# A mixture-of-experts kernel with interleaved slots in each pair of pages, two PSUM banks for turned tokens, and gathers with other waits

### What does this kernel compute?

```python
xn = layernorm(x)
# attention over channels, for each batch
q, k, v = xn @ Wq, xn @ Wk, xn @ Wv
s = (softmax(q.T @ k / sqrt(8)) @ v.T).T @ Wo
# mixture of experts, for each token
scores = softmax(xn @ gate_weight.T)            # 32 experts in 8 groups
masked = scores of the 3 groups with the highest maximum, else 0
w, idx = top_k(masked, 6);  w = w / (w.sum() + 1e-20)
y = sum over the 6 chosen e of w_e * ((silu(xn @ w1[e].T) * (xn @ w3[e].T)) @ w2[e].T)
shared = (silu(xn @ sw1.T) * (xn @ sw3.T)) @ sw2.T
out = x + s * silu(y + shared)
```

### What was edited?

A pair of pages has 256 consecutive slots. Before, the first 128 rows of the pair are its first page and the next 128 its second. After, they alternate: row 2i is slot i of the first page, and row 2i + 1 slot i of the second. A pair's load and store then move one piece of 2 KB for each partition instead of two of 1 KB, and VectorE computes the new slot numbers of a batch with five more instructions. Turned tokens alternate between PSUM banks 0 and 1, and the transposes wait for the low part of two pairs before. The sums trail by 24 pairs instead of 26, and the gathers wait for counts that TensorE reaches two pairs sooner. The gathers no longer carry a bound for their indices. TensorE leaves out the last page of the last pair, which never holds a token.

```diff
-BEHIND = 4 * DEEP + 2
+BEHIND = 4 * DEEP
+LAST_PAGES = 1
...
+def pages_in(p):
+    return LAST_PAGES if p == PAIRS - 1 else 2
...
+        in_order, in_page, page_odd = (sb(n, [P, BATCH_ROWS], I32) for n in ("in_order", "in_page", "page_odd"))
...
             def rows_of_pair(p):
-                return slots_d[p * (2 * P):(p + 1) * (2 * P), :].rearrange("(h p) c -> p h c", p=P)
+                return slots_d[p * (2 * P):(p + 1) * (2 * P), :].rearrange("(p h) c -> p (h c)", p=P)
...
-                sp.dma_start(slot[:, 2 * k:2 * k + 2, :], rows_of_pair(p)).then_inc(s_slot[k], 16)
+                sp.dma_start(slot[:, 2 * k:2 * k + 2, :].rearrange("p h c -> p (h c)"), rows_of_pair(p)).then_inc(s_slot[k], 16)
...
-                sp.dma_start(rows_of_pair(p), y_e[:, p % DEEP, :].rearrange("p (h c) -> p h c", h=2)).then_inc(
-                    s_store[p % DEEP], 16)
+                sp.dma_start(rows_of_pair(p), y_e[:, p % DEEP, :]).then_inc(s_store[p % DEEP], 16)
...
-                ahead = at // 2 + 20
+                ahead = at // 2 + 18
                 if at % 2 == 0:
                     pool.wait_ge(s_eab_ps, min(ahead + 1, PAIRS))
                 else:
                     pool.wait_ge(s_ehT_ps, min(ahead, PAIRS))
                 pool.indirect_dma_start(gath[:, at % GATH_RING, :], None, slots_d[:, :],
-                                        bass.IndirectOffsetOnAxis(ap=slot_at[:, rank_of(at):rank_of(at) + 1], axis=0),
-                                        bounds_check=SLOTS - 1, oob_is_err=False).then_inc(s_gath[at % GATH_RING], 16)
+                                        bass.IndirectOffsetOnAxis(ap=slot_at[:, rank_of(at):rank_of(at) + 1], axis=0)
+                                        ).then_inc(s_gath[at % GATH_RING], 16)
...
-                act.activation(xT[p % 2][:, 0].rearrange("p h c n -> p (h c n)"), ps[:, 0, :], ACT.Copy,
+                act.activation(xT[p % 2][:, 0].rearrange("p h c n -> p (h c n)"), ps[:, p % 2, :], ACT.Copy,
                                scale=X_UP).then_inc(s_eThi, 1)
...
             def turn_rows(p):
-                if p >= 1:
-                    pe.wait_ge(s_eT, p)
+                if p >= 2:
+                    pe.wait_ge(s_eT, p - 1)
                 pe.wait_ge(s_slot[p % DEEP], p // DEEP * 16 + 16)
-                for h in range(2):
+                for h in range(pages_in(p)):
                     for c in range(HC):
-                        mm = pe.transpose(ps[:, 0, (h * HC + c) * P:(h * HC + c + 1) * P],
+                        mm = pe.transpose(ps[:, p % 2, (h * HC + c) * P:(h * HC + c + 1) * P],
                                           slot[:, 2 * (p % DEEP) + h, c * P:(c + 1) * P], ident[:])
                 mm.then_inc(s_eT_ps, 1)
...
-                for h in range(2):
+                for h in range(pages_in(p)):
...
-                dve.tensor_scalar(slot_at[:, b * BATCH_ROWS:(b + 1) * BATCH_ROWS].rearrange("p (t k) -> p t k", k=TOP_K),
-                                  top8[:, :, 0:TOP_K], -1.0, None, ALU.add).then_inc(s_slots, 1)
+                then(dve.tensor_scalar(in_order[:].rearrange("p (t k) -> p t k", k=TOP_K), top8[:, :, 0:TOP_K], -1.0, None,
+                                       ALU.add))
+                dve.tensor_scalar(in_page[:], in_order[:], P - 1, 1, ALU.bitwise_and, ALU.logical_shift_left)
+                then(dve.tensor_scalar(page_odd[:], in_order[:], 7, 1, ALU.logical_shift_right, ALU.bitwise_and))
+                dve.tensor_tensor(in_page[:], in_page[:], page_odd[:], ALU.bitwise_or)
+                then(dve.tensor_scalar(in_order[:], in_order[:], -2 * P, None, ALU.bitwise_and))
+                dve.tensor_tensor(slot_at[:, b * BATCH_ROWS:(b + 1) * BATCH_ROWS], in_order[:], in_page[:],
+                                  ALU.bitwise_or).then_inc(s_slots, 1)
...
             def low_rows(p):
                 dve.wait_ge(s_eThi, p + 1)
-                dve.scalar_tensor_tensor(xT[p % 2][:, 1].rearrange("p h c n -> p (h c n)"), ps[:, 0, :], X_UP,
+                dve.scalar_tensor_tensor(xT[p % 2][:, 1].rearrange("p h c n -> p (h c n)"), ps[:, p % 2, :], X_UP,
                                          xT[p % 2][:, 0].rearrange("p h c n -> p (h c n)"),
                                          ALU.mult, ALU.subtract).then_inc(s_eT, 1)
```

### What did one profiled run look like?

One profiled execution on the slowest core, in us unless ns is written; L12 is line 12 of the kernel. 1 busy time (PEld: TensorE's weight loads), 2 busy tenths in 40 slices (PEclk: granted clock), 3 DMA queues, 4 the chain that ended last, 5 costly groups with the idle time before them and its releaser, 6 DMA issues.

```text
span 731.4 us, 14022 instructions
## 1 busy us (share of the span) xinstructions
PE 559.4 (76%) x3756; PEld 454.3 (62%) x3756; DVE 498.4 (68%) x1460; ACT 356.2 (49%) x730; POOL 393.7 (54%) x401
## 2 busy tenths in 40 slices
PE   8768878868886875709999877878877878777960
PEld 6456657656655663508997666767666667666740
DVE  7956888668867766905554677757776766776765
ACT  4525554546454524406665455545455545455531
POOL 1275667756775766730005655555655555656563
PEclk9988998979797988859999999999999989999995
DMA  9999585848663534453668888878888878888864
GB/s 330 412 392 394 200 322 183 320 156 321 220 246 107 181 116 157 145 129 116 208 203 248 253 250 274 254 232 276 270 251 267 257 242 241 268 252 271 257 193 146
DMA packets 128713, 174.78 MB, mean 239 GB/s; under 512 B 12290, under 2 KB 113410, under 8 KB 127746
## 3 DMA queue, kind: packets, MB, share of 16 engines
q1 hardware_dynamic: 104706, 108.29, 44.5%
q0 software_dynamic: 18432, 50.36, 22.5%
q10 hardware_dynamic: 5504, 15.24, 5.5%
HBM read 81.56 MB, written 92.27 MB: 238 GB/s over the span
## 4 chain that ended last, share of the span: by engine, by line
PE 45%; DVE 14%; issue 14%; ACT 10%; another core or an unknown queue 8%; POOL 7%; DMA 2%; ACTq 0%; SPq 0%; POOLq 0%; DVEq 0%
PE ps L765 17%; PE ps L753 8%; POOL slots_d L433 7%; PE ps L785 6%; PE ps L670 4%; PE ps L654 3%; PE ps L775 3%; PE ps L662 3%; DVE work L1056 2%; ACT work L582 2%; ACT early L611 2%; DVE acc L1039 1%; DVE w_all L964 1%; ACT work L604 1%
## 5 line engine op out<-in xcount | busy, mean ns | idle before, releaser
L451 POOL DMA_INDIRECT early<-slots_d,slot_at x192 | 200.1, 1042 | 204.0 <-PE ps L775 126.9
L433 POOL DMA_INDIRECT slots_d<-early,slot_at x192 | 191.5, 998 | 124.8 <-issue 50.0
L765 PE MATMUL ps<-w_all,work 128*128 x1344 | 172.0, 279 | 0.0
L765 PEld LDWEIGHTS ps<-w_all,work 128*128 128x128 f16 x1344 | 131.3, 100 | 20.2 <-issue 1.5
L1056 DVE SCALAR_TENSOR_TENSOR work<-ps,work 128x512 f16<-128x512 f32 x112 | 77.1, 688 | 88.8 <-ACT work L582 79.5
L753 PE MATMUL ps<-ident,work 128*128 128x128 f32 x448 | 73.3, 288 | 78.7 <-issue 39.5
L753 PEld LDWEIGHTS ps<-ident,work 128*128 128x128 f32 x448 | 51.3, 145 | 97.2 <-issue 48.2
L611 ACT ACTIVATE early<-ps 128x512 f32<-128x512 f32 x112 | 67.4, 602 | 66.6 <-remote 41.6
L785 PE MATMUL ps<-w_all,work 128*128 x672 | 94.4, 278 | 3.6 <-issue 3.6
L582 ACT ACTIVATE work<-ps 128x512 f16<-128x512 f32 x112 | 67.2, 600 | 48.7 <-PE ps L753 28.7
L589 ACT ACTIVATE work<-ps 128x256 f32<-128x256 f32 x112 | 43.2, 385 | 78.7 <-PE ps L765 68.5
(11 more groups left out here) (147 smaller groups left out, 746.6 us busy)
## 6 DMA issues: line engine op xcount, KB each, us to landing
work<-slots_d SPq DMA_DIRECT2D x112, 256.0 KB
slots_d<-early SPq DMA_DIRECT2D x112, 256.0 KB
slots_d<-pad SPq DMA_DIRECT2D x7, 3072.0 KB
w_all<-in_wexp ACTq DMA_DIRECT2D x7, 1536.0 KB
slots_d<-work SPq DMA_DIRECT2D x1, 5120.0 KB, 19.2
s_all<-in_x SPq DMA_DIRECT2D x8, 512.0 KB, 6.1
ysh_d<-work ACTq DMA_DIRECT2D x8, 512.0 KB
early<-ysh_d SPq DMA_DIRECT2D x32, 128.0 KB
```

Source lines behind the costliest of these rows:

```text
L433: pool.indirect_dma_start(slots_d[:, :], bass.IndirectOffsetOnAxis(ap=slot_at[:, at:at + 1], axis=0), xn[b % XN_RING][:, t, :], None).then ...
L451: pool.indirect_dma_start(gath[:, at % GATH_RING, :], None, slots_d[:, :], bass.IndirectOffsetOnAxis(ap=slot_at[:, rank_of(at):rank_of(at) ...
L765: mm = pe.matmul(ps[:, 2 + p % 2, h * 2 * I:(h + 1) * 2 * I], xT[p % 2][:, x_low, h, k, :], w16[:, bass.ds(at + (w_low * WEXP + k * 2 * I) ...
```

### How long did it take before?

| | |
|---|---|
| time, median of 3 runs | 732.16 us (725.69 to 738.03) |
| profiled execution | 733.45 us, span 731.4 us, mean granted clock 0.907 |
| busy share of the span | PE 76%, DVE 68%, PEld 62%, POOL 54%, ACT 49% |
| DMA | 174.78 MB in 128,713 packets, mean 239 GB/s |
| hardware queue of SyncE (q1) | 104,706 packets, 108.29 MB, 44.5% of 16 engines' span |
| software queue of the scatters and gathers (q0) | 18,432 packets, 50.36 MB, 22.5% |

### What happened to the run time?

Slower: a run takes 2.2% more time than it did.

The changed kernel takes 748.24 us (median of 10 runs, 739.48 to 751.47) against 732.39 us before (10 runs, 725.69 to 738.66): a ratio of 1.0222 with a 95% interval of 1.0169 to 1.0274. It is slower, by 2.2%, where 708 us had been forecast; whether by more than 2% the interval leaves open. The profiled execution took 746.89 us, with a span of 745.1 us and a mean granted clock of 0.892 (0.907 before).

The account below looks back on a forecast made before the run. Under the gathers, late transfers on DMA engines 0.85 busy were held to feed the chain that slows TensorE's pairs. 732 less 12 (packets), 14 (second bank) and 4 (end), plus 5 (routing), gave 707, so 708 us, between 692 and 725.

Parts of the forecast that it names:

- The rival that was named: Under the gathers: stores land late for sooner gathers, VectorE's sums stall each pair by 0.2 us; 755 us, chance 0.06.
- something outside the engines: ScalarE's eviction under the gathers: its 25.4 us of waits were read as waiting for a store six pairs old.
- Packets: Slot loads and stores: half the packets, 24.1 to 22.3 us of DMA time a pair, 0.13 us a pair, 12 us.
- the step from DMA time to pace: Pairs under the gathers: 4% less DMA time a pair was taken as 0.13 us a pair over 92 pairs.
- Second bank: Row transposes on TensorE: moved ahead of a wait of 0.46 us, gaining 0.15 us a pair, 14 us.
- a third of the wait: Transposes' wait of 0.46 us: a third gained, 0.15 us a pair; waiting in a hidden stage or for stores keeps the rest.
- Routing: Five more small VectorE instructions for each of eight batches: 19 us if all on the path, 5 us taken as cost.
- The end: Kernel's end: two pairs fewer of sums, some finishing and half a pair less on TensorE, about 4 us gained.

### Why was the prediction wrong?

The forecast was 708 us, faster with a chance of 0.68; measured were 748.24 us, 2.2% slower than before.

- **Main cause.** Each gather waits until TensorE has reached a certain pair. These counts were set two pairs sooner, and the forecast priced this only as a gain at the end; a loss of over 2% had a chance of 0.06. With nothing but these counts put back, the changed kernel took 717.68 us, 0.9835 of the kernel before. So this one number turned a gain of 1.7% into a loss of 2.2%, about 30 us. With the sums' place put back as well (718.38 us), TensorE, from 335 us to its last matmul, was idle 57.2 us instead of 71.7 and busy 302.3 us instead of 322.8. Before, a gather was let go by TensorE's count, in step with the pairs. With the sooner count it waits for something else, in the changed kernel for the store of a pair to land (91.6 us of GpSimd's waits in 300 us), and so goes at any point of a pair's work, and in runs of up to seven back to back. While GpSimd issues such a run, what waits for TensorE starts late: in the timeline an eviction waited 4.67 us for products whose records ended before it began to wait, and TensorE's semaphore for them rose only 0.08 us before it started. TensorE then ran dry for 4.85 us, and its granted clock was 0.50 from 506 to 510 us.
- **That long runs do this** was shown apart from stores: with the counts late and the gathers let go six at a time, the kernel took 831.12 us against 718.38, with the DMA engines less busy (0.55 to 0.66 against 0.76 to 0.86). In 25 of 28 such runs five or six of TensorE's semaphore rises came together, 1.15 to 1.46 us after the run's last gather. How much of the 30 us is due to the length of the runs, and how much to their falling on the signal that the SiLU needs, was not separated. In the changed kernel the longest wait of the SiLU was 5.9 us (2.0 before). With the counts and sums put back it was 2.4 us; there runs of four hold the eviction, by 3.3 us, and TensorE waits no longer than 2.8 us.
- **The rival that was named** (sooner gathers need stores that land late, VectorE's sums stall the pairs, 755 us, chance 0.06) pointed at the right part and near the right time, by a wrong mechanism: the sums waited 1.8 us in 200. The step that failed was to take the eviction's waits for "something outside the engines" for late stores. In the kernel before, from 400 to 700 us, 24 evictions waited over 1 us, and each time the store that they need had landed at least 15.4 us earlier; in 23 of them TensorE's semaphore rose 0.08 us before the start. They were late news already, in pairs and fours of gathers, and the timeline showed it: one eviction waited 2.62 us to 506.01, for products that the records end at 502.78, while GpSimd issued until 505.97.
- **Packets, 12 us expected: nothing came.** The DMA time of the layout was sized about right: from 330 to 380 us a packet took 50.3 ns before and 90.5 after, 52.2 and 49.7 ns for each KB, 5% where 4% was forecast. But the step from DMA time to pace failed. The kernel before with the sooner gathers alone took 1.0375 of the time before, and with the layout and all else but the second bank 1.0402. That was measured with the sooner counts in both; with the late counts, layout and second bank were only run together.
- **Second bank, 14 us expected: about right.** Taking it out of the changed kernel cost 12 us (760.31 against 748.24). The transposes' wait went, from 39.2 us in 200 to none, and the products behind them now wait 25.9, so a part of it is left as gain. The forecast took a third of the wait for it without working that out, so the agreement in size is partly luck.
- **Routing, 5 us expected: no loss seen.** From 320 to 330 us TensorE ran 40 matmuls after against 7 before, so the second stage began no later.
- **The end, 4 us expected: about 3.** From the end of TensorE's last matmul to the end of the span it took 15.6 us, 18.7 before.
- **Put together**, 732 less 12 for the second bank and 3 for the end, plus 30 for the sooner counts, makes 747; 748.24 was measured.

### What carries over to other kernels?

When a software-issued DMA is let go sooner, ask what will pace it then: a wait that looks redundant may be what keeps GpSimd in step with TensorE. Keep runs of gathers short and in step with TensorE (letting them go one or two at a time throughout was not tried here), and look in the timeline for consumers that start just after a run of gathers ends. A wait labelled as remote is such a sign, if TensorE's work was done and whatever else the instruction needs had landed long before. A long idle piece of TensorE can cost more than itself: in the piece of 4.85 us shown above the clock fell at 506.0 us and stayed at 1.2 GHz until 512.8, 5.2 us into the work that followed.

### What did the runs show of the hardware that was not expected?

While GpSimd issued indirect gathers back to back, TensorE's results reached the other engines late: a SiLU waited up to 5.9 us in the changed kernel, and with gathers let go by six the long waits of the eviction were some 4.2 us each. With these runs of six the rises of TensorE's semaphores stopped during a run and came together 1.15 to 1.46 us after it (25 of 28 runs); in the changed kernel VectorE's came in between, 0.02 us after its instructions ended. Where between the array and the waiting engine the news is held was not found. Packets of 2 KB cost 49.7 ns for each KB against 52.2 in packets of 1 KB, and a gather without a bound took 971 ns on GpSimd against 1042 before, and 1022 in the changed kernel with the bound put back; neither was seen to move the time.
